# Weight products of a graph convolution in f16 parts, with the aggregated halves added before them

**Profiler page.** The page is one execution under the profiler, slowest core; times in us unless marked ns, Lnnn a source line. Parts: engine busy times, 40 slices in busy tenths (PEclk is TensorE's granted clock), DMA queues, the critical chain, the costliest instruction groups (busy, mean ns, idle before and its releaser), DMA issues.

```text
span 1688.7 us, 30563 instructions
## 1 busy us (share of the span) xinstructions
PE 1473.4 (87%) x9036; PEld 925.5 (55%) x9036; DVE 1108.2 (66%) x3298; ACT 575.0 (34%) x956; POOL 940.1 (56%) x1273
## 2 busy tenths in 40 slices
PE   5999999989999999999999799919888888888874
PEld 3555555557544375567776677705544444444443
DVE  5999999952733445535423561639878887888777
ACT  0444444431111110101011380216555555555551
POOL 0322222377777767777776000077777777777770
PEclk9999999989999999979699899959999999999998
DMA  5211111120111250120000000083333333333340
GB/s 109 67 57 56 60 60 60 59 26 2 37 42 43 77 139 22 42 57 2 4 3 2 1 8 17 8 103 93 90 91 87 86 86 91 88 86 87 90 101 15
DMA packets 122386, 95.15 MB, mean 56 GB/s; under 512 B 54262, under 2 KB 110355, under 8 KB 122195
## 3 DMA queue, kind: packets, MB, share of 16 engines
q1 hardware_dynamic: 93058, 69.58, 14.8%
q0 software_dynamic: 27648, 24.55, 7.6%
q10 hardware_dynamic: 1608, 0.06, 0.1%
HBM read 72.98 MB, written 21.13 MB: 56 GB/s over the span
## 4 chain that ended last, share of the span: by engine, by line
PE 47%; POOL 21%; DVE 14%; issue 10%; ACT 3%; DMA 3%; POOLq 1%; ACTq 0%; DVEq 0%
POOL adj L602 20%; PE ps L1541 17%; PE ps L1593 6%; DVE H L701 5%; PE ps L1428 3%; PE ps L1744 2%; PE ps L1567 2%; PE ps L1640 2%; PE ps L1434 2%; PE ps L1723 2%; PE ps L1457 2%; PE ps L1656 2%; DVE H L702 2%; ACT adj L1344 1%; PE ps L1520 1%
## 5 line engine op out<-in xcount | busy, mean ns | idle before, releaser
L1744 PE MATMUL ps<-adj 128*128 128x392 f16 x2496 | 438.3, 333 | 82.2 <-DVE adj L1133 82.2
L579 POOL DMA_INDIRECT zst<-in_node_type,zix x416 | 417.0, 1002 | 157.4 <-issue 131.3
L602 POOL DMA_INDIRECT adj<-hv_nodes,H x416 | 407.6, 980 | 132.6 <-issue 125.5
L1744 PEld LDWEIGHTS ps<-adj 128*128 128x128 f16 x2496 | 238.1, 99 | 254.0 <-DVE adj L1133 83.8
L1541 PE MATMUL ps<-adj,H 128*96 128x384 f16 (+3 forms) x1800 | 309.1, 330 | 4.2 <-ACT H L1281 4.2
L1541 PEld LDWEIGHTS ps<-adj,H 128*96 128x96 f16 (+1 forms) x1800 | 197.9, 112 | 104.6 <-issue 11.5
L701 DVE TENSOR_SCALAR H<-dinv_q,big 128x400 f16<-128x400 f16 x784 | 200.0, 317 | 26.8 <-PE ps L1428 26.6
L1428 PE MATMUL ps<-H 128*128 128x400 f16 x784 | 162.5, 339 | 21.3 <-DVE H L702 20.1
L548 POOL COPY big<-big 128x12 f32 x196 | 31.4, 198 | 221.5 <-DVE H L702 180.2
L1428 PEld LDWEIGHTS ps<-H 128*128 128x128 f16 x784 | 81.2, 116 | 105.8 <-issue 60.4
L1224 ACT ACTIVATE adj<-ps 128x400 f32 (+1 forms) x196 | 98.7, 504 | 112.4 <-PE ps L1428 108.6
(11 more groups left out here) (312 smaller groups left out, 2039.8 us busy)
## 6 DMA issues: line engine op xcount, KB each, us to landing
adj<-type_src_rows SPq DMA_DIRECT2D x104, 119.0 KB
adj<-gate_edges SPq DMA_DIRECT2D x104, 96.0 KB
S<-in_edge_attr SPq DMA_DIRECT2D x104, 80.0 KB
zst<-in_node_type,zix POOLq DMA_INDIRECT x416
adj<-hv_nodes,H POOLq DMA_INDIRECT x416
gate_edges<-big SPq DMA_DIRECT2D x26, 192.0 KB
gate_edges<-S SPq DMA_DIRECT2D x26, 192.0 KB, 2.0
relu<-big SPq DMA_DIRECT2D x6, 648.0 KB
```

The lines of the kernel that those rows point to most:

```text
L579: g.indirect_dma_start(out=zst[:, j % 2, k:k + 1], out_offset=None, in_=d["node_type"][:, None], in_offset=bass.IndirectOffsetOnAxis(ap=zi ...
L602: g.indirect_dma_start(out=lh[:, b % LB, k, :], out_offset=None, in_=HV_d, in_offset=bass.IndirectOffsetOnAxis(ap=ldst[:, c:c + 1], axis=0 ...
L1744: ins = mm(ps[:, 2 * g_ + c, 0:SH], mst[:, par, k, 2 * FW * g_:2 * FW * (g_ + 1), :].rearrange("p m a -> p (m a)"), ohn[:, par, k, c * SH: ...
```

**Old kernel.**

- time, median of 3 (lowest to highest): 1693.2 us (1689.85 to 1698.55)
- profiled execution: 1690.54 us, span 1688.7 us
- TensorE busy: 1473.4 us (87%)
- VectorE busy: 1108.2 us (66%)
- ScalarE busy: 575.0 us (34%)
- GpSimd busy: 940.1 us (56%)
- first feature convolution, first propagation to last ReLU: 438.0 to 590.9 us

**Computes.**

```python
def gcn_conv(x, W, b, src, dst, n):
    h = x @ W
    ...
    norm = dinv[s] * dinv[d]
    out = jax.ops.segment_sum(h[s] * norm[:, None], d, num_segments=n)
    return out + b
...
te1 = relu(t @ Wt1 + bt1)
h = batchnorm(relu(gcn_conv(h, Wc1, bc1, src, dst, n) + te1), g1, be1)
te2 = relu(t @ Wt2 + bt2)
h = batchnorm(relu(gcn_conv(h, Wc2, bc2, src, dst, n) + te2), g2, be2)
```

**Patch.** For the first feature convolution alone: the split features are laid feature by feature with the two parts side by side, and a propagation group takes the high or the low part of the first 128 features, so its weights are read at every second f16. ScalarE takes the high part out of PSUM times 4096, VectorE adds the low part from PSUM to it, multiplies by the degree factor and splits the sum again in two f16 parts `x16` and `y16` (`merge_parts`). The weights come later, in f32, and are split in two f16 parts too, with factors of 64. A product block is then three f16 matmuls of 128 rows and one of 96 rows, in which the 16 remaining features' three products are stacked (`stack_rest`), instead of two f32 products of 128 rows and one of 32. The ReLU undoes the factor of 64. Twelve dummy matmuls stand ahead of the last products instead of eight. Of the 25 row sums, four move ahead into the convolution before, six stay in this one instead of twelve, eleven are in the next instead of nine, four come after as before.

```diff
--- before.py
+++ after.py
@@ -39,6 +39,7 @@
 C2P = 2 * C
 EPS = 1e-5
 LOW = 4096.0
+WUP = 64.0
 
 WIN = 16
 NWIN = -(-N // WIN)
@@ -135,6 +136,7 @@
         hY = big[:, 2400:3600].rearrange("p (t f) -> p t f", f=C)
         H1 = H[:, 0:2400].rearrange("p (t g h f) -> p t g h f", g=1, h=2, f=C)
         H3 = H[:, :].rearrange("p (t g h f) -> p t g h f", g=9, h=2, f=16)
+        H144 = H[:, :].rearrange("p (t g f h) -> p t g h f", g=1, f=C3, h=2)
         H288 = H[:, :].rearrange("p (t m) -> p t m", m=2 * C3)
         H98 = H[:, 0:NT * (C2P + 2)].rearrange("p (t m) -> p t m", m=C2P + 2)
         H1n = H98[:, :, 0:C2P].rearrange("p t (g h f) -> p t g h f", g=1, f=C)
@@ -272,6 +274,12 @@
                 flat = Sflat[0:rows, w_ * k:w_ * (k + 1)]
             return flat.rearrange("p (m n) -> p m n", m=m)
 
+        w_first, w_small, w_high = (cols[:, k:k + 1] for k in (28, 30, 29))
+        w_in, w_rest = big[:, 0:C9], big[:, C9:2 * C9]
+        w16 = wreg[:, :].bitcast(F16).rearrange("p (b f) -> p b f", f=C9)
+        x16, y16 = (S[:, 1, k:k + SW // 2].bitcast(F16) for k in (0, SW // 2))
+        stack = S[0:96, 2, 0:SW // 2].bitcast(F16)
+        rest_f = S[96:P, 2, :]
         merge_new, merge16 = wreg[:, 704:784], wreg[:, 1152:1232]
 
         names = """l_apart l_last_oh merge_ready third_done third_evac gate_zero in_gate in_small in_edges in_types in_x in_cw tables_tt tables_T t_onehot t_mm t_evac tn_stored
@@ -428,11 +436,11 @@
             sp.dma_start(CM_d, merge_new).then_inc(s["const_kept"], 16)
             sp.wait_ge(s["bn_aff"], 1)
             sp.wait_ge(s["const_kept"], 32)
-            w3g = w.rearrange("p (g f) -> p g f", g=3)
-            for r in range(8):
-                j, rows_ = r // 2, slice(16 * r, 16 * r + 16)
-                sp.dma_start(w3g[rows_, 0:2, :], d["Wc1"][0:P, :].rearrange("(g x f) c -> f x g c", g=2, x=4)[:, j, :, :]).then_inc(s["w1_in"], 16)
-                sp.dma_start(w3g[rows_, 2, :], d["Wc1"][P:C3, :]).then_inc(s["w1_in"], 16)
+            sp.wait_ge(s["h_ready"], 2 * NPART)
+            sp.dma_start(w_in, d["Wc1"][0:P, :]).then_inc(s["w1_in"], 16)
+            for j in range(0, P, 32):
+                for h in range(2):
+                    sp.dma_start(w_rest[j + h:j + 32:2, :], d["Wc1"][P:C3, :]).then_inc(s["w1_in"], 16)
             for q in range(4):
                 dinv_quarter(1, q)
                 if q:
@@ -881,21 +889,88 @@
             step(v.tensor_scalar(half16, half16, (1.0 / LOW - 1.0) / FW, 1.0, ALU.mult, ALU.add))
             v.tensor_scalar(merge_new[:, 0:64], iota16[:, 0:64], row_c, half16, ALU.is_equal, ALU.mult)
             v.tensor_scalar(merge_new[:, 64:80], iota16[:, 0:16], row_f, half16, ALU.is_equal, ALU.mult).then_inc(s["merge_ready"], 1)
+            dve.wait_ge(s["merge_ready"], 1)
+            step(v.tensor_scalar(row_i, row_src, 1, None, ALU.bitwise_and))
+            step(v.tensor_copy(w_high, row_i))
+            step(v.tensor_scalar(w_high, w_high, -1.0, 1.0, ALU.mult, ALU.add))
+            step(v.tensor_scalar(w_first, w_high, WUP - 1.0 / WUP, 1.0 / WUP, ALU.mult, ALU.add))
+            step(v.tensor_scalar(w_small, w_high, 1.0 / WUP, None, ALU.mult))
             for par in range(2):
                 dve.wait_ge(s[f"gstored{par}"], 16 * (NPAIR // 2))
             step(v.memset(Sflat[:, 2048:3 * SW], 0.0))
+            def out_degree(t):
+                v.tensor_reduce(rtot[:, t:t + 1], adj[:, t, :], AX, ALU.add)
+
             for t in range(NT):
+                if t in (0, 6):
+                    out_degree(t // 3)
+                    out_degree(t // 3 + 1)
                 dve.wait_ge(s["n1_done"], t + 1)
                 i = v.scalar_tensor_tensor(bigC3[:, t, :], ps[:, 4 + t % 4, 0:C3], dinv[:, t:t + 1], wreg[:, C3:2 * C3],
                                            ALU.mult, ALU.add).then_inc(s["n1_evac"], 1)
             dve.wait_ge(s["n1_evac"], NT)
             bn_nodes(0, bigC3, C3, wreg[:, 2 * C3:3 * C3], wreg[:, 3 * C3:4 * C3])
-            split(bigC3, H3, dinv, relu=True)
-            dve.wait_ge(s["w1_in"], 256)
-            v.tensor_scalar(wreg[:, :], wreg[:, :], half16, None, ALU.mult).then_inc(s["w1_ready"], 1)
-
-            def out_degree(t):
-                v.tensor_reduce(rtot[:, t:t + 1], adj[:, t, :], AX, ALU.add)
+            split(bigC3, H144, dinv, relu=True)
+            dve.wait_ge(s["w1_in"], 144)
+            v.tensor_scalar(w16[:, 2, :], w_in, 1.0 / WUP, None, ALU.mult)
+            v.tensor_scalar(w16[:, 5, :], w_rest, w_small, None, ALU.mult)
+            v.tensor_scalar(w16[:, 0, :], w_in, WUP, None, ALU.mult)
+            step(v.tensor_scalar(w16[:, 3, :], w_rest, w_first, None, ALU.mult))
+            v.scalar_tensor_tensor(w16[:, 1, :], w_in, WUP, w16[:, 0, :], ALU.mult, ALU.subtract)
+            step(v.scalar_tensor_tensor(w16[:, 4, :], w_rest, WUP, w16[:, 3, :], ALU.mult, ALU.subtract))
+            step(v.tensor_scalar(w16[:, 4, :], w16[:, 4, :], w_high, None, ALU.mult))
+            v.tensor_copy(w16[32:64, 3, :], w16[32:64, 4, :])
+            v.tensor_copy(w16[64:96, 3, :], w16[64:96, 5, :]).then_inc(s["w1_ready"], 1)
+
+            def merge_parts(q):
+
+                hw, wq_ = QW[q] // 2, QW[q]
+                u = UNIT0[1] + 2 * q + 1
+                bank = 2 * (u % 2)
+                t_ = S[:, 0, 0:wq_]
+                tc_ = t_.rearrange("p (c w) -> p c w", c=2)
+                dve.wait_ge(s["spmm_evac"], u)
+                dve.wait_ge(s["spmm_done"], u + 1)
+                v.tensor_tensor(tc_, ps[:, bank:bank + 2, 0:hw], tc_, ALU.add).then_inc(s["spmm_evac"], 1)
+                dve.wait_ge(s["spmm_evac"], u + 1)
+                step(v.tensor_tensor(t_, t_, dinv_q[:, 0:wq_], ALU.mult))
+                if q:
+                    quarter_used(dve, 1, q - 1)
+                step(v.tensor_scalar(x16[:, 0:wq_], t_, 1.0 / LOW, None, ALU.mult))
+                return v.scalar_tensor_tensor(y16[:, 0:wq_], x16[:, 0:wq_], -LOW, t_, ALU.mult, ALU.add)
+
+            def stack_rest(q):
+
+                hw, wq_ = QW[q] // 2, QW[q]
+                dve.wait_ge(s["third_done"], q // 2 + 1)
+                for c in range(2):
+                    r0 = third_rows(q, c)[0]
+                    ins = v.scalar_tensor_tensor(rest_f[:, c * hw:(c + 1) * hw], ps[r0:r0 + 32, 7, 0:hw], LOW, dinv_q[r0:r0 + 32, c * hw:c * hw + hw],
+                                                 ALU.mult, ALU.mult)
+                step(ins)
+                if q:
+                    quarter_used(dve, 1, q - 1)
+                v.tensor_scalar(stack[32:64, 0:wq_], rest_f[:, 0:wq_], 1.0 / LOW, None, ALU.mult)
+                v.tensor_scalar(stack[0:32, 0:wq_], rest_f[:, 0:wq_], 1.0 / LOW, None, ALU.mult)
+                step(v.tensor_scalar(stack[64:96, 0:wq_], rest_f[:, 0:wq_], 1.0 / LOW, None, ALU.mult))
+                step(v.tensor_scalar(stack[64:96, 0:wq_], stack[64:96, 0:wq_], -LOW, None, ALU.mult))
+                return v.tensor_tensor(stack[64:96, 0:wq_], stack[64:96, 0:wq_], rest_f[:, 0:wq_], ALU.add)
+
+            def merged_conv(rows, m):
+                for q in range(4):
+                    dve.wait_ge(s["dinv_in"], 16 * (q + 1))
+                    if q % 2:
+                        step(stack_rest(q))
+                        merge_parts(q).then_inc(s["third_evac"], 1)
+                    else:
+                        merge_parts(q)
+                        stack_rest(q).then_inc(s["third_evac"], 1)
+                    if q:
+                        stats_of(1, q - 1, rows, m)
+                    if q < 3:
+                        out_degree(4 + 2 * q)
+                        out_degree(5 + 2 * q)
+                stats_of(1, 3, rows, m)
 
             def feature_conv(i, rows, m):
                 for q in range(4):
@@ -912,19 +987,18 @@
                         v.tensor_tensor(S[:, gi, 0:QW[q]].rearrange("p (c w) -> p c w", c=2), ps[:, bank:bank + 2, 0:hw],
                                         dinv_q[:, 0:QW[q]].rearrange("p (c w) -> p c w", c=2), ALU.mult).then_inc(s["spmm_evac"], 1)
                         if q < 3:
-                            out_degree(12 * (i - 1) + 3 * q + gi)
+                            out_degree(10 + 4 * q + gi)
                     dve.wait_ge(s["third_done"], 2 * (i - 1) + q // 2 + 1)
                     for c in range(2):
                         r0, at = third_rows(q, c)
                         ins = v.tensor_tensor(S[r0:r0 + 32, 2, at:at + hw], ps[r0:r0 + 32, 7, 0:hw], dinv_q[r0:r0 + 32, c * hw:c * hw + hw], ALU.mult)
                     ins.then_inc(s["third_evac"], 1)
                     if q < 3:
-                        out_degree(12 * (i - 1) + 3 * q + 2)
+                        out_degree(10 + 4 * q + 2)
+                    if q < 2:
+                        out_degree(10 + 4 * q + 3)
                     if q:
                         stats_of(i, q - 1, rows, m)
-                if i == 1:
-                    for t in (9, 10, 11):
```

(54 more changed lines are left out.)

**Outcome.** New time over old: 0.9687, so faster.

The kernel takes 1639.64 us (median of 4, 1635.59 to 1653.13) against 1695.83 us for the one before (median of 4 on the same chip): a ratio of 0.9687, with a 95% interval of 0.9624 to 0.975. The profiled execution took 1638.74 us.

A forecast was written before the change was run, and what follows sets the result against it. The prediction took TensorE to bound the first feature convolution without a gap. Gains of 38.6 us (first three quarters) and 8 (last), less 3.4 and 1 for row sums and stores, made 42 us: 1651 us, range 1637 to 1668.

The forecast's parts named there:

- eight blocks of products: First feature convolution, each of its first three quarters: TensorE's weight products fall from 18.15 to 5.3 us, 38.6 us together.
- VectorE's merging: First feature convolution: merge, statistics and two row sums take under 20 us a quarter, hidden behind about 24 on TensorE.
- The last quarter: End of the first feature convolution: merge 4.1 us, statistics 4.6, eight blocks at about 0.7 each; gain about 8 us.
- a fourth row sum ahead of the statistics: Second convolution's early quarters: one more row sum costs up to 3.4 us where weight products wait for the statistics.
- the earlier sums and on bunched stores: Row sums moved earlier and stores coming bunched: a cost of about 1 us.
- The strongest way to the other side: Propagation's 400 matmuls: stride-two weight reads could make each 0.28 us instead of 0.165, costing 46 us; slower 0.04.
- forecast sum: Whole kernel: 38.6 + 8 - 3.4 - 1 = 42 us gained, for a time of 1651 us; faster 0.91.

**Why the prediction was right, and where its sum fell short.**

**The main cause.** The kernel is faster because the first feature convolution fell from 153.5 to 106.3 us, 47.2 of the 51.8 us between the two profiled spans. TensorE bounds it in both kernels up to the last quarter, so what is taken from its weight products there is taken from the end. The prediction put this at eight blocks of products of 18.15 us (48 f32 instructions) becoming 5.3 us (32 f16 ones), in each of three quarters, 38.6 us in all; they became 5.24, 5.23 and 5.23 us, 38.75 in all. VectorE's merging stayed hidden there, as the prediction had it: TensorE was busy for all of the 70.5 us ahead of the last quarter's merge. With f16 products put into the kernel before and nothing else changed, the convolution lost 32.4 of the 47.2 us.

**The last quarter.** Forecast: about 4.1 us of merge, 4.6 us of statistics, then blocks at about 0.7 us, a gain of 8 us. From the end of the last propagation group to the last statistics it was 23.3 us before and is 15.0 after, a gain of 8.3 us: 3.8 us of merge, 3.7 of statistics, and 6.8 from the first ReLU to the start of the last statistics (0.6), where part of the products ran at 0.35 us each at a granted clock of 0.50 (a share of 2.4 GHz), twice the 0.18 of the group ahead of them at 1.00. So the blocks took longer than forecast, and merge and statistics a little less. That VectorE's work now stands in the way of the end shows in a run that put the row sums back: with three of them, 10 us, ahead of the last statistics this stretch took 21.5 us and the convolution 114.3.

**What each part of the change does.** With the products in plain f16 alone, row sums at their old places, the first convolution took 121.1 us, 32.4 less than before; with the whole change but the old places of the sums 114.3; with the whole change 106.3; with the new places alone 153.5. The parts don't add up singly: the new places are worth 8 us, 6.5 of them in the last quarter, only once the products are short; in the kernel before, TensorE's 19.67 us of last products hid the sums. The step from eight to twelve dummy matmuls was not run by itself.

**The price in the second convolution.** Forecast: up to 3.4 us for a fourth row sum ahead of the statistics. It cost 4.4 us, 101.15 to 105.56, and with two of its row sums moved into the first convolution it was 101.15 again. The products waited 2.7 us longer, within the forecast. The sum left out what follows the pause: the propagation group behind it took 9.91 us instead of 8.23, with a granted clock of 0.51 to 0.60 in its first 3.8 us. The forecast also put about 1 us on the earlier sums and on bunched stores. The first convolution did start 1.7 us later, but with the new places alone it started at 437.7 us, as early as before (438.0), so this delay is not shown to be the sums'.

**Strided weights.** The strongest way to the other side, that reading the propagation's weights at every second f16 would slow its matmuls, did not happen: a load takes 98 ns, as before, and 50 matmuls take 8.23 us, as before.

**The step that was mis-sized.** The forecast sum was 42 us and the time 1651 us; the ratio of 0.9687, on the 1693.2 us that the forecast started from, makes it about 53 us. The term that is missing is the stretch after the second convolution, where the batch norm is worked into the next weights and 25 tiles are multiplied by them: 35.3 us at a granted clock of 0.61 in the profiled execution before, 25.2 us at 0.94 in the one after. The prediction had no term for the clock there. Without this stretch the two profiled spans differ by 41.7 us, which is the forecast sum. So the mechanism held, while it is in part luck that the median of 1639.64 us still fell into the forecast range of 1637 to 1668: nothing in the forecast allowed for these 10 us.

**What stays open.** Whether the change causes this is not settled. In single profiled executions the stretch had a clock of 1.00 and 0.94 in the two kernels where TensorE pauses for row sums in the second convolution, and of 0.61, 0.62, 0.85 and 0.95 in the four where it doesn't. So a pause is not needed for the high clock. The mean clock over the whole span, which does not say where it was low, points to the pause raising the odds. The kernel before with the new places of the sums alone had 0.957 (median of 10 executions, 0.950 to 0.963) where the kernel before had 0.951 (median of 13, 0.949 to 0.959). The kernel after had 0.958 to 0.962 in three executions of 1635.6 to 1640.5 us and 0.951 in a fourth of 1653.1 us. With the pause taken out of it, one execution had 0.959 and took 1628.8 us, and three had 0.950 to 0.952 and took 1641.9 to 1650.2 us. At a like clock, then, the kernel without the pause is the faster one, and the high clock came less often; that fits its median, 1643.9 us, not being below the 1639.6 of the kernel after. Four executions each are few, and the new places alone took 1688.5 us against 1693.3, which is the same within noise. How a pause would act on a clock that falls only later is not shown.

**What to carry to other kernels.**

Price a product by its instructions and their pace from the rows of the same stage: f32 products, two instructions each at 0.38 us, became f16 ones of one instruction at 0.165, and extra products and extra VectorE passes were cheap as long as they stayed behind TensorE. Look for what ends the last round once the long engine is short, here merge, statistics and row sums on VectorE, and move filler work out of that round, not just anywhere: in the next convolution the same filler stood ahead of statistics that a ReLU waits for, and cost 4.4 us. Count the pause that a wait makes in TensorE, and also the slower clock that these traces show behind some of these pauses. Ahead of a forecast, look at the granted clock of the stretches behind the change, since one that stands at half level can hand back, or take, ten microseconds that no line of the diff explains.

**What the runs showed of the hardware.**

- Products of 32 rows among products of 128 rows didn't hide their weight loads here: three plain f16 products a block, one of them of 32 rows, took 0.74 us (24 in 5.90 us), with 0.29 us of idle weight loading before each load of 32 rows, while three of 128 rows and one of 96 took 0.66 us (32 in 5.24 us), both at a granted clock of 1.00. The 32 rows also lay at other partitions than the 96; which of the two counts is not shown.
- Weights read at every second f16 load as fast as contiguous ones, 98 ns for 128 columns; 108 contiguous columns in f16 took 134 to 136 ns. The Trainium skill, in "TensorE: Matmul & The Clock Gate", section "Weight-path perf modes — Fast Weight Load (FWL) and DoubleRow", has the fast weight load for full 128-column weights that are not f32, over a wide range of column steps. This trace agrees in that 108 columns took longer than 128 and the step of two cost nothing; loads of 32 columns took 97 ns, no longer than those of 128.
- The same 25 tiles behind the second convolution ran at mean granted clocks from 0.61 to 1.00 in six profiled executions, 35.5 to 23.0 us long. In the kernel before the clock fell to the 1.2 GHz level inside this stretch, after TensorE had been busy for 100.5 of the 101.2 us ahead of it; in the kernel before with plain f16 products TensorE had been busy for 100.4 of 101.1 us, and the mean clock was 0.95.
- Behind some pauses of TensorE the granted clock was at the 1.2 GHz level for some microseconds. With plain f16 products, TensorE was idle for 3.1 us and then ran at 0.50 for the next 9.4 us. In the kernel after, it was idle for 2.5 us in the second convolution, ran at 1.00 for 1.7 us and then at 0.51 to 0.60 for 3.8 us; the kernel before with the new places of the sums alone shows the same pause and the same 9.91 us for the group behind it.
